# Recommendation tower in fp32: x0 spread in rows of 2 KB, another order of pairs around chunk 1's layer 0, and chunk 1's gathers in one run

**Profiler page.** The page is one execution under the profiler, slowest core; times in us unless marked ns, Lnnn a source line. Parts: engine busy times, 40 slices in busy tenths (PEclk is TensorE's granted clock), DMA queues, the critical chain, the costliest instruction groups (busy, mean ns, idle before and its releaser), DMA issues.

```text
span 126.6 us, 1094 instructions; the slowest of 8 cores (122.2 to 126.6 us)
## 1 busy us (share of the span) xinstructions
PE 100.6 (79%) x374; PEld 67.4 (53%) x374; DVE 79.5 (63%) x83; ACT 63.1 (50%) x82; POOL 78.0 (62%) x49
## 2 busy tenths in 40 slices
PE   0039759994840299999955999999999999999992
PEld 0014159982210285955533677666676876766660
DVE  1000094995790025199955898999989899993301
ACT  4001544768500707100899969886998936330200
POOL 1878770578891941930538997789768999910000
PEclk9999977999999559999999999999999999999959
DMA  2797048269997001399997000000000000000000
GB/s 33 248 303 206 6 80 258 29 136 226 254 204 178 6 5 26 51 203 232 220 203 254 3 0 0 5 0 0 0 0 0 0 0 0 0 5 0 0 0 0
DMA packets 4053, 10.67 MB, mean 84 GB/s; under 512 B 1226, under 2 KB 2219, under 8 KB 3644
## 3 DMA queue, kind: packets, MB, share of 16 engines
q1 hardware_dynamic: 3408, 10.45, 33.6%
q0 software_dynamic: 640, 0.16, 1.8%
HBM read 10.44 MB, written 0.16 MB: 84 GB/s over the span
## 4 chain that ended last, share of the span: by engine, by line
PE 60%; POOL 12%; DMA 10%; ACT 9%; issue 6%; DVE 1%; DVEq 0%
PE psum L699 20%; PE psum L689 18%; POOL gat L358 12%; PE psum L707 10%; DMA gat<-table_dram,index 9%; PE psum L662 5%; PE psum L669 3%; ACT high L425 3%; ACT left_rows L410 2%; PE psum L781 2%; ACT psum L462 2%; PE psum L712 2%; DMA ids_sb<-ids_dram 1%; DVE logit L599 1%; ACT left L452 1%
## 5 line engine op out<-in xcount | busy, mean ns | idle before, releaser
L366 POOL TENSOR_TENSOR low<-prod,high 128x1024 fp32r<-128x1024 f32 x21 | 50.0, 2399 | 17.8 <-ACT high L425 17.7
L582 DVE TENSOR_TENSOR prod<-spread,psum 128x1024 f32<-128x1024 f32 x31 | 36.7, 1214 | 2.9 <-ACT psum L462 2.9
L699 PE MATMUL psum<-high,high_w_L 128*128 128x512 f32 x58 | 24.9, 429 | 10.1 <-ACT high L425 10.1
L689 PE MATMUL psum<-prod,w_sb 128*128 128x512 f32 x60 | 28.5, 598 | 2.4 <-DVE prod L556 1.9
L425 ACT ACTIVATE high<-prod 128x1024 fp32r<-128x1024 f32 x21 | 21.9, 1054 | 12.2 <-DVE prod L582 11.8
L358 POOL DMA_INDIRECT gat<-table_dram,index x20 | 20.9, 1046 | 10.3 <-issue 5.5
L699 PE MATMUL psum<-high,low_w_L 128*128 128x512 f32 x58 | 23.3, 402 | 0.0
L707 PE MATMUL psum<-low,high_w_L 128*128 128x512 f32 x58 | 21.6, 453 | 0.0
L699 PEld LDWEIGHTS psum<-high,high_w_L 128*128 128x128 f32 x58 | 11.1, 192 | 16.2 <-issue 9.2
L689 PEld LDWEIGHTS psum<-prod,w_sb 128*128 128x128 f32 x60 | 10.9, 189 | 13.0 <-issue 9.8
L536 DVE TENSOR_TENSOR prod<-left,psum 128x512 f32<-128x512 f32 (+3 forms) x15 | 12.2, 860 | 5.2 <-PE psum L669 5.1
(11 more groups left out here) (46 smaller groups left out, 82.6 us busy)
## 6 DMA issues: line engine op xcount, KB each, us to landing
spread<-x_rows SPq DMA_DIRECT2D x8, 320.0 KB, 8.4
spread<-x_rows SPq DMA_DIRECT2D x8, 192.0 KB, 5.2
spread<-w_split_dram SPq DMA_DIRECT2D x1, 1024.0 KB, 5.9
spread<-x_rows SPq DMA_DIRECT2D x8, 128.0 KB, 3.6
spread<-w_split_dram SPq DMA_DIRECT2D x1, 896.0 KB
w_sb<-w_dram SPq DMA_DIRECT2D x2, 384.0 KB
w_sb<-w0a_dram SPq DMA_DIRECT2D x1, 512.0 KB, 5.0
spread<-w0b_dram SPq DMA_DIRECT2D x1, 512.0 KB, 6.3
```

The lines of the kernel that those rows point to most:

```text
L366: pool.tensor_tensor(low[:, h, :, :], prod[:, RING_AT[item] % RING, :, :], high[:, h, :, :].bitcast(F32), ALU.subtract).then_inc(pool_low, 1)
L582: dve.tensor_tensor(to, spread[:, c, g, :].unsqueeze(1).to_broadcast([P, 2, N]), x[c][:, :, :], ALU.mult).then_inc(prod_done, 1)
L689: last = pe.matmul(z[c], w_sb[kind][:, at + t, :], prod[:, RING_AT[item] % RING, t, :], start=starts and t == 0, stop=ends and t == 1)
L699: pe.matmul(z[c], v[kind][:, at + t, :], high[:, h, t, :], start=starts and t == 0 and v is high_w, stop=False)
```

**Old kernel.**

| | us |
|---|---|
| time, median of 3 runs | 129.21 (127.93 to 130.04) |
| the profiled execution's own time | 128.81 |
| its span, slowest core | 126.6 (cores 122.2 to 126.6) |
| TensorE matmuls busy | 100.6 (79%) |
| VectorE busy | 79.5 (63%) |
| GpSimd busy | 78.0 (62%) |
| ScalarE busy | 63.1 (50%) |

**Computes.**

```python
e = stack([tbl_f[ids[:, f]] for f in range(39)], axis=1)     # [512, 39, 16] embeddings
# _L0_rec_ref(e, w0, w1, w2, b0, b1, b2): x0 = xk = e, three layers of 128 outputs
for idx, (W, b) in enumerate(params):
    z = einsum('bhd,bkd,hks->bsd', x0, xk, W) + b[None, :, None]
    z = relu(z)
    if idx != 2:
        xk = z[:, :64, :]
        direct.append(z[:, 64:, :])
    else:
        direct.append(z)
z = sum(concatenate(direct, axis=1), axis=-1)
h = concatenate([z, dense_ctx], axis=1)
h = maximum(h @ W_top1 + b_top1, 0); h = maximum(h @ W_top2 + b_top2, 0); y = h @ W_top3
```

**Modification.** x0 is spread by one DMA for each of the ten row groups (2 KB for each partition), in the order in which the pairs of chunk 0's layer 1 use them, instead of by four DMAs for each of three pieces (4, 6 and 10 KB for each partition). The pieces whose arrival is waited for are now six. Pair 3 of chunk 0's layer 1, a whole one, moves from before chunk 1's layer 0 to after it, and pair 6 ahead of it. In the first six items the low sum comes four items after its main sum, not two. GpSimd issues all ten gathers of chunk 1 at once, and makes chunk 1's repeated rows before the low part of the layer 2 weights. The gathers are waited for in four groups, and ScalarE repeats chunk 1's left rows at two places. The load of the layer 2 whole weights, and what follows it, waits for chunk 1's gathers. Six outputs of chunk 1's layer 0 are taken after one item.

```diff
--- before.py
+++ after.py
@@ -42,14 +42,15 @@
 G0 = len(TILES0)
 
 G1 = GAT
-PIECES = ((0, 2), (2, 5), (5, 10))
-
-GROUPS = ((0, 2), (2, 9), (9, 10))
+PIECES = ((0, 1), (1, 2), (2, 3), (3, 5), (5, 7), (7, 10))
+
+GROUPS = ((0, 2), (2, 7), (7, 9), (9, 10))
 
 RING = 8
 HRING = 6
 BANKS = 8
 LOW_BEHIND = 2
+FIRST_LOW_BEHIND = 4
 WARM_UPS = 4
 
 
@@ -61,8 +62,8 @@
 
 ORDER = {
     (1, "L0"): ((0, None), (1, None), (2, None), (3, None)),
-    (0, "L1"): ((0, None), (1, None), (2, "pool"), (3, None), (4, "pool"), (5, "pool"),
-                (6, "pool"), (7, "tile"), (8, "pool"), (9, "pool")),
+    (0, "L1"): ((0, None), (1, None), (2, "pool"), (4, "pool"), (5, "pool"), (6, "pool"),
+                (7, "tile"), (8, "pool"), (3, None), (9, "pool")),
     (1, "L1"): ((4, "pool"), (5, "tile"), (6, "pool"), (0, None), (7, "pool"), (8, "tile"),
                 (9, "pool"), (1, None), (2, "pool"), (3, None)),
     (0, "L2"): ((0, "pool"), (1, "tile"), (2, "pool"), (3, None), (4, "pool"), (5, "tile"),
@@ -92,6 +93,9 @@
 def way(item):
     return WAYS[item]
 
+
+
+SPREAD_ORDER = [g for g, _ in ORDER[0, "L1"]]
 
 
 PROD_NUMBER = {x: n + 2 for n, x in enumerate(ITEMS)}
@@ -104,14 +108,18 @@
 RING_AT = {x: G0 + n for n, x in enumerate(RINGED)}
 
 
+def low_behind(n):
+
+    return FIRST_LOW_BEHIND if n < CUT else LOW_BEHIND
+
+
 def sums_in_order():
 
     out = []
     for n, x in enumerate(ITEMS):
         out.append((x, "main"))
-        if n >= LOW_BEHIND and way(ITEMS[n - LOW_BEHIND]):
-            out.append((ITEMS[n - LOW_BEHIND], "low"))
-    return out + [(x, "low") for x in ITEMS[-LOW_BEHIND:] if way(x)]
+        out += [(ITEMS[m], "low") for m in range(n + 1) if m + low_behind(m) == n and way(ITEMS[m])]
+    return out + [(x, "low") for m, x in enumerate(ITEMS) if m + low_behind(m) >= len(ITEMS) and way(x)]
 
 
 SUMS = sums_in_order()
@@ -130,12 +138,11 @@
 
 
 
-LEFT_ROWS_AFTER = (0, "L1", 1)
+LEFT_ROWS_AFTER = {(0, "L1", 1): range(0, 2), (0, "L1", 2): range(2, len(GROUPS))}
 LEFT_AFTER = (0, "L1", 2)
 RIGHT_AFTER = (0, "L1", 4)
 PARTS = 7
-OUTPUTS_AFTER = {(0, "L1", 7): ((1, "L0"), (0, 1, 2)), (0, "L1", 8): ((1, "L0"), (3, 4, 5)),
-                 (0, "L1", 9): ((1, "L0"), (6,))}
+OUTPUTS_AFTER = {(0, "L1", 8): ((1, "L0"), (0, 1, 2, 3, 4, 5)), (0, "L1", 9): ((1, "L0"), (6,))}
 for _before, _now in (((0, "L1"), (1, "L1")), ((1, "L1"), (0, "L2")), ((0, "L2"), (1, "L2"))):
     for _n in range(PARTS):
         OUTPUTS_AFTER[_now + (ORDER[_now][_n + 2][0],)] = (_before, (_n,))
@@ -304,11 +311,11 @@
                              ).then_inc(x0_stored[c], 16)
 
             def load_spread(c, p):
-                at, end = PIECES[p]
-                for q in range(FPT):
-                    row = x0_dram[c, GAT * q + at:GAT * q + at + 1, 0:1]
-                    sp.dma_start(spread[q * QUAD:(q + 1) * QUAD, c, at:end, :].rearrange("p g n -> p (g n)"),
-                                 bass.AP(row.tensor, row.offset, [[0, QUAD], [1, (end - at) * N]])
+
+                for g in SPREAD_ORDER[slice(*PIECES[p])]:
+                    row = x0_dram[c, g:g + 1, 0:1]
+                    sp.dma_start(spread[:, c, g, :],
+                                 bass.AP(row.tensor, row.offset, [[GAT * N, FPT], [0, QUAD], [1, N]])
                                  ).then_inc(spread_in[c][p], 16)
 
             sp.dma_start(ids_sb[:, :, :], ids).then_inc(ids_in, 16)
@@ -328,6 +335,9 @@
             sp.wait_ge(x0_stored[0], 16)
             for p in range(len(PIECES)):
                 load_spread(0, p)
+
+            for n, (at, end) in enumerate(GROUPS):
+                sp.wait_ge(gathered[1][n], 16 * (end - at))
             sp.dma_start(w_sb["L2"][:, :, :], w2).then_inc(whole_in, 16)
             sp.dma_start(wt1c_sb[:, :], wt1c).then_inc(top_in, 16)
             sp.dma_start(ctx_sb[:, :], ctxT).then_inc(top_in, 16)
@@ -373,26 +383,23 @@
             pool.wait_ge(index_ready, 1)
             for j in range(GAT):
                 gather(0, j)
-            for j in range(*GROUPS[0]):
+            for j in range(GAT):
                 gather(1, j)
 
+
             pool.wait_ge(right_done[0], HALVES)
-            for j in range(GROUPS[0][1], GAT):
-                gather(1, j)
-
-
-            pool.wait_ge(high_w_ready, 2)
-            pool.tensor_tensor(low_w["L2"][:, :, :].rearrange("p t s -> p (t s)"), to_split["L2"],
-                               high_w["L2"][:, :, :].rearrange("p t s -> p (t s)").bitcast(F32),
-                               ALU.subtract).then_inc(low_w_ready, 1)
-
-
+            pool.wait_ge(blank_ready, 3)
             for n, (at, end) in enumerate(GROUPS):
                 pool.wait_ge(gathered[1][n], 16 * (end - at))
             pool.tensor_copy(gat[:, 1, GAT:2 * GAT, :], gat[:, 1, 0:GAT, :]).then_inc(twice_ready, 1)
             pool.wait_ge(twice_ready, len(GROUPS) + 1)
             pool.wait_ge(right_done[0], HALVES)
             pool.tensor_copy(shifted("right"), shifts_of(1)).then_inc(right_rows_ready, 1)
+
+            pool.wait_ge(high_w_ready, 2)
+            pool.tensor_tensor(low_w["L2"][:, :, :].rearrange("p t s -> p (t s)"), to_split["L2"],
+                               high_w["L2"][:, :, :].rearrange("p t s -> p (t s)").bitcast(F32),
+                               ALU.subtract).then_inc(low_w_ready, 1)
 
             for item in ITEMS:
                 if way(item) == "pool":
@@ -486,9 +493,9 @@
             for item in ITEMS:
                 if way(item):
                     take_high(item)
-                if item == LEFT_ROWS_AFTER:
+                if item in LEFT_ROWS_AFTER:
                     act.wait_ge(left_done[0], LEFT_COPIES)
-                    for n in range(len(GROUPS)):
+                    for n in LEFT_ROWS_AFTER[item]:
                         repeat_left(1, n)
                 if item == LEFT_AFTER:
                     for n in range(1, LEFT_COPIES, 2):
@@ -551,7 +558,7 @@
 
                 c, kind, g = item = ITEMS[0]
                 slot = RING_AT[item] % RING
-                dve.wait_ge(spread_in[0][0], 16 * FPT)
+                dve.wait_ge(spread_in[0][0], 16)
                 dve.wait_ge(first_x, PARTS - 1 + 2)
                 dve.tensor_tensor(prod[:, slot, 0, :], spread[:, c, g, :], x[0][:, 0, :], ALU.mult
                                   ).then_inc(prod_done, 1)
@@ -564,11 +571,11 @@
                 if item == FIRST_OF[c, kind]:
                     dve.wait_ge(x_ready[c, kind], PARTS - 1)
                 if item == FIRST_OF[1, "L1"]:
-                    for p in range(len(PIECES)):
-                        dve.wait_ge(spread_in[1][p], 16 * FPT)
-                for p, (at, _) in enumerate(PIECES):
-                    if item == (0, "L1", at):
-                        dve.wait_ge(spread_in[0][p], 16 * FPT)
+                    for p, (at, end) in enumerate(PIECES):
+                        dve.wait_ge(spread_in[1][p], 16 * (end - at))
+                for p, (at, end) in enumerate(PIECES):
+                    if item == (0, "L1", SPREAD_ORDER[at]):
+                        dve.wait_ge(spread_in[0][p], 16 * (end - at))
                 if way(item) == "tile":
                     if TILE_NUMBER[item] > 1:
                         dve.wait_ge(tile_low, TILE_NUMBER[item] - 1)
```

**After the run.** The kernel now needs 25.6% more time.

The changed kernel takes 162.06 us (161.75 to 162.38, four runs) beside 129.5 us: 1.256 times the time of before, 95% interval 1.240 to 1.271. The forecast was 119.5 us. The profiled execution took 161.82 us, its slowest core 159.8; the spans of its eight cores lie in two groups, five at 146.9 to 150.0 us and three at 157.0 to 159.8.

The account below looks back on a forecast made before the run. Late data, not an engine, was taken as the bound: chunk 1's gathers leave TensorE idle. Savings of 7.3, 1.3 and about 1 us give 9.6, with 0 to 3 given back: span about 117, time 119.5 us, range 116.5 to 124.5.

Parts of the forecast that it names:

- the new spread DMAs only make the packets shorter: In x0's spread: packets shrink from 4, 6 and 10 KB to 2 KB, so a small gather packet waits less.
- The sum: 7.3 us of TensorE idle, 1.3 for left transposes, about 1 for four matmuls before them: 9.6 us.
- The strongest way to the other side: 2 KB packets slow each 2.6 MB spread, gathers end with the queue, idle stays, products wait: 129.5 us; slower: 0.03.
- its wait of 4.56 us: GpSimd's wait between chunk 1's second and third gather; without it, the late gather is issued near 27.2 us, not 31.78.
- the gathers land at 30 to 32: Chunk 1's late gather lands at 30 to 32 us, not 40.89, so left rows are ready before TensorE needs them.
- 9.6 us are won: TensorE's saving before chunk 1's first layer-1 product (67.82) and matmul (70.71), all of it on the path.
- 0 to 3 us were to be given back: From 31 to 60 us TensorE, VectorE and ScalarE run nearly full and six outputs come in one run: 0 to 3 us lost.

**Why the prediction was wrong.**

119.5 us was forecast and 162.1 measured. The main cause of the slowdown is the form of the new spread DMAs. The change replaces DMAs over 32 partitions by one over all 128, whose source is described by three dimensions, 4 x 32 x 512. Such a DMA ran on four of the sixteen DMA engines: share 0.26 and 101 GB/s, where the old form, with 32 outermost, had 1.03 and 249. Chunk 1's first layer-1 product then waited 29.84 us for its spread. With only this put into the old kernel, packets as long as ever, it took 155.3 us instead of 128.8; with the old form put back into the changed kernel, it took 131.1 instead of 162.1. The Trainium skill, "DMA: Bandwidth & Descriptors", section "Why a DMA increments its semaphore by 16 and not by 1", states that the number of engines is the largest, up to 16, that divides the slowest dimension of both access patterns. Here these are 128 and 4, which gives 4, and the trace agrees with its share of 0.26.

The second cause is that GpSimd issues chunk 1's gathers in one run, without its old pause between the second and the third. With this pause put back alone the changed kernel took 151.8 us, 10.3 us less.

Point by point:

- That the new spread DMAs only make the packets shorter, from 4, 6 and 10 KB to 2 KB: this is the step that failed. The sum had no term for the spread itself, and its form cost 26.9 us (151.8 against 124.9, both with GpSimd's pause). The edit was read as a change of packet length alone, and not as a change of what stands outermost. On four engines the length made no difference that can be seen: 2 KB packets ran at 101 GB/s and packets of up to 10 KB at 99. What 2 KB packets do on sixteen engines, and whether they let a gather through sooner as was argued, stays open.
- The strongest way to the other side was named as 2 KB packets that move the spread more slowly and leave the gathers as late as before, priced at 129.5 us. The place was right, since the products do wait for their spread. The mechanism was wrong, and the size was off by 32.6 us; slower than before had been given a chance of 0.03. On the slowest core the time from the first issue of chunk 1's spread to the product that needs it was 31.5 us (69.53 to 101.04) where it had been 16.1 (51.72 to 67.82), which is 15.4 us more. The x0 store ahead of it, issued while chunk 0's slow spread and the weights behind it were still in the same queue, took 7.5 us, where it had taken 2.4.
- That GpSimd, without its wait of 4.56 us, issues chunk 1's ninth gather near 27.2 us, and that the gathers land at 30 to 32: the issue came at 25.6 to 29.0 us, depending on the core, which is about right. On the five cores of the changed kernel without the first hole the last gather was in at 33.2 to 35.5 us, later than forecast but before the 39.6 to 42.0 of the old kernel. What was not seen is what the run of gathers collides with. While they were issued, VectorE or ScalarE waited up to 13.5 us for chunk 0's first transposes on three of the eight cores, and the slowest core sets the time. The old kernel with only its pause taken away shows the same stall on two cores, VectorE waiting 9.83 us on one. The pause in the old kernel was a protection, not an oversight.
- That 9.6 us are won, all of it on the path, so that the span falls to about 117 us: with the old form of the spread and the run of gathers, the best core has chunk 1's first layer-1 product at 59.28 us instead of 67.82 and a span of 116.2. That it meets the forecast is in part luck. This core has the old long packets, and on the five others without a stall the last gather was in only at 38.1 to 38.6 us, with spans of 117.5 to 120.8. And this gain and the stall come from the same edit. With the old spread and the pause, no core stalls and only 4.0 us of gain are left (124.9 us, ratio 0.966 to 0.983); on the slowest core the gather that is waited for lands at 37.1 us instead of 30 to 32, and TensorE still idles 3.46 us there.
- The sum itself was not kept to: 0 to 3 us were to be given back for engines that run nearly full, but 126.6 - 9.6 is already the 117 us of the forecast, with nothing given back.

In times: 4.0 us gained by the new order and what goes with it, 26.9 lost by the form of the spread, 10.3 lost by the run of gathers. These are differences between one run and the next, so 26.9 + 10.3 - 4.0 gives the 33.2 us between the last of them and the first by their making (32.6 were measured; the rest is the old kernel's own median, 128.9 in one comparison and 129.5 in the other). They also depend on each other. The form of the spread cost 26.5 us in the old kernel and 30.9 in the changed one with its run of gathers; the run of gathers cost 10.3 us with the slow spread, 6.2 with the old one (131.1 against 124.9), and no time that is clear of the scatter in the old kernel (130.0 against 129.0).

**What to carry to other kernels.**

When a diff merges several DMAs into one, read the outermost dimension of both sides before the packet length: here a count of 4 in front cost 26 us and more, and the packet length nothing that could be seen. In a trace, a DMA share stuck near a simple fraction (0.26 here) while consumers wait is the sign of it; the old form, on all sixteen engines, showed a share near 1. And ask of a pause that seems idle what it keeps apart, looking at all cores: one core of eight that stalls takes the gain of the others, since the slowest core sets the time.

**What the runs showed of the hardware.**

- Four engines gave 101 GB/s, 25 each. Sixteen gave 217 to 249 in the old kernel's two spreads and the loads beside them, 14 to 16 each. Giving up three quarters of the engines cost a factor of 2.1 to 2.5, not 4.
- SyncE's issue was held up by the slow queue: in the changed kernel the fifth and later DMAs of a spread took 1.1 to 4.5 us each to issue (median 2.5), where an issue before took 0.42. Everything behind them in SyncE's program came later too: the last copy of chunk 1's left side ended at 54.99 us, and its x0 store was issued at 62.03. With only three DMAs for each spread, in the old kernel with the new outermost dimension, those took 0.5 us each to issue, but a small load behind them took 13.62.
- While indirect gathers were in flight with no pause, VectorE or ScalarE on some cores waited up to 13.5 us for transposes that TensorE had finished by the profile. In the records of the changed kernel's slowest core TensorE's transposes end at 22.6 us and VectorE starts at 32.17; the last gather had been issued at 26.98, and GpSimd's own wait ended at 32.41. It showed on two or three cores in each profile of such a kernel, not always the same ones. The profile names no releaser for these waits ("remote"), and in the kernel before, with its pause, one core had such a wait too, of 5.4 us up to 33.07, which began while its gathers were still being issued; each of the three other kernels with the pause shows one or two, of 2.3 to 3.1 us. Whether the signal or the records of TensorE are late, and by what path the gathers hold it up, stays open.
